# Both edges of the first attention stage in a six-stage transformer kernel: no barriers there, and the first batch of a stage prepared inside the stage before

## The edit

At the first edge the engines no longer wait for the end of `moe0` as a whole. Its last turn now makes the first attention batch: transposes after chunk 23, their two-part split, the value bias rows after chunks 26 and 28, the first query projection after chunk 30 and the first key projection before the last "down" product. The transposes of the three FP4 weights, which stood together after chunk 28, stand after chunks 25, 27 and 29. The attention stage then waits for the last sum of `moe0` on TensorE alone.

Of the first batch's eight value groups four stay in the first pair and go through banks 7, 5 and 6 in turn; the other four go one to a pair in pairs 0 to 3.

At the second edge the last turn of `attn0` prepares the first batch of `moe1`: transposes and split in pair 12, router logits in pair 13, the ranking in pair 14, the routing weights' transposition in pair 15. The first three "up" products, and two chunks on VectorE and ScalarE, stand between the last attention products, and `moe1` begins its loop without them. The preparation functions of an expert stage (`m_prep_...`, `m_up`, `m_chunk`, `m_square`) have the bodies of the inner functions that they replace (`prep_...`, `up`, `chunk`, `square`).

```diff
         ACT_STEP = 6
         PARTS = [1 + CH // 4, CH // 4, 3 * NPR // 4 + NPR // 4, 3]
 
-        def numbered(part):
+        FP4_AT = (2 * CH - 7, 2 * CH - 5, 2 * CH - 3)
+
+        def numbered(part, only=None):
 
             n0 = sum(PARTS[:part])
             return [(n0 + i, bank[7] if part == 3 else bank[(n0 + i) % 4], group)
-                    for i, group in enumerate(weight_groups()[part])]
+                    for i, group in enumerate(weight_groups()[part]) if only in (None, i)]
 
         Q0 = 2 * CH + 1
...
 
+        def first_tensor(pe, host, T, g):
+
+            s = M["attn0"]
+            if g == CH + 7:
+                pe.wait_ge(s["yn"], TPB)
+                for t in range(TPB):
+                    last = nc.tensor.transpose(bank[5][:, t * P:(t + 1) * P], yn[:, t, :], ident[:, :])
+                last.then_inc(s["yT"], 1)
+            if g in (CH + 10, CH + 12):
+                h = (g - CH - 10) // 2
+                pe.wait_ge(load["w1"], 16 * 5)
+                pe.wait_ge(s["lo"], 1)
+                pe.wait_ge(setup["bvc"], h)
+                for p in range(4 * h, 4 * h + 4):
+                    last = nc.tensor.matmul(bank[5][:, p % 4 * P:(p % 4 + 1) * P], bqk[:, p, 2:3].broadcast_to([P, P]),
+                                            ident[:, :], start=p % 4 == 0, stop=p % 4 == 3, skip_group_check=True)
+                last.then_inc(setup["bv"], 1)
+            if g in (CH + 14, G):
+                c = 1 if g == G else 0
+                if c:
+                    pe.wait_ge(setup["hi"], sum(PARTS))
+                else:
+                    pe.wait_ge(setup["bvc"], 2)
+                o = bank[7 if c else 5][:, :]
+                nc.tensor.matmul(o, qkvT_hi[:, c, 0:P], yT_hi[0][:, :], start=True, stop=False)
+                nc.tensor.matmul(o, qkvT_hi[:, c, 0:P], yT_lo[0][:, :], start=False, stop=False)
+                nc.tensor.matmul(o, qkvT_lo[:, c, 0:P], yT_hi[0][:, :], start=False, stop=True)\
+                    .then_inc(s["pk" if c else "pq"], 1)
+
+        def first_scalar(act, host, T, g):
+            s = M["attn0"]
+            if g == CH + 7:
+                act.wait_ge(s["yT"], 1)
+                act.wait_ge(host["u"], T.at(G, CH))
+                nc.scalar.activation(yT_hi[0][:, :], bank[5][:, :], ACT.Copy).then_inc(s["hi"], 1)
+            if g == CH + 14:
+                act.wait_ge(s["pq"], 1)
+                nc.scalar.activation(q2[0][:, :], bank[5][:, :], ACT.Identity, bias=bqk[:, 0, 0:1]).then_inc(s["qe"], 1)
+
+        def first_vector(dve, host, T, g):
+            s = M["attn0"]
+            if g == CH + 8:
+                dve.wait_ge(s["hi"], 1)
+                nc.vector.tensor_tensor(yT_lo[0][:, :], bank[5][:, :], yT_hi[0][:, :].bitcast(F32), ALU.subtract)\
+                    .then_inc(s["lo"], 1)
+            if g in (CH + 10, CH + 12):
+                h = (g - CH - 10) // 2
+                dve.wait_ge(setup["bv"], h + 1)
+                nc.vector.tensor_copy(bv[:, h * S:(h + 1) * S], bank[5][:, :]).then_inc(setup["bvc"], 1)
+            if g == G:
+                dve.wait_ge(s["pk"], 1)
+                nc.vector.tensor_scalar(k2[0][:, :], bank[7][:, :], bqk[:, 0, 1:2], None, ALU.add).then_inc(s["ke"], 1)
...
-                    chunk(T, g, first)
+                    if not (g < 2 and first and name != stages[0]):
+                        chunk(T, g, first)
                     for b, k in prepared(T, g):
...
                         quantise_vector(dve, (g - 3) // 2)
+                    if last and following(name) and following(name)[2] == "attn0":
+                        first_vector(dve, s, T, g)
                     if g == 4 and not first:
                         add_out(T, -1)
                     if g == CH + 4:
                         add_out(T, 0)
-                if name == stages[0] and last:
-                    weights_vector(dve, 3)
+                if last and following(name) and following(name)[2] == "attn0":
+                    first_vector(dve, s, T, G)
                 if last:
...
                 dve.wait_ge(load["x0"], 16)
                 ln_stats(dve, s, Turn(0, 2, base), 0, LINKS)
                 ln_norm(dve, s, Turn(0, 2, base), 0)
-            else:
-                dve.wait_ge(after(name), 1)
-            for part, step in enumerate((prep_lo, prep_sigmoid, prep_rank)):
-                if name == stages[0] and part < 2:
-                    weights_vector(dve, part)
-                if name == stages[0] and part == 1:
-                    dve.wait_ge(load["bias"], 16)
-                if name == stages[0] and part == 2:
-                    dve.wait_ge(setup["tri"], 1)
-                step(Turn(0, 2, base), 0)
-            if name == stages[0]:
+                for part, step in enumerate((prep_lo, prep_sigmoid, prep_rank)):
+                    if part < 2:
+                        weights_vector(dve, part)
+                    if part == 1:
+                        dve.wait_ge(load["bias"], 16)
+                    if part == 2:
+                        dve.wait_ge(setup["tri"], 1)
+                    step(Turn(0, 2, base), 0)
                 weights_vector(dve, 2)
                 dve.wait_ge(load["x"], 16)
...
                     if name == stages[0] and last and g == 3 + 2 * ACT_STEP:
                         act.wait_ge(setup["fq"], ACT_STEP)
                         fp4_weights_step(ACT_STEP).then_inc(setup["fq"], 1)
-                    if name == stages[0] and last and g == G - 4:
-                        weights_scalar(act, 3)
+                    if name == stages[0] and last and g in FP4_AT:
+                        weights_scalar(act, 3, FP4_AT.index(g))
+                    if last and following(name) and following(name)[2] == "attn0":
+                        first_scalar(act, s, T, g)
                 if last:
                     evac(T, 1)
 
-            if name != stages[0]:
-                act.wait_ge(after(name), 1)
-            for part, step in enumerate((prep_hi, prep_exp, prep_wT)):
-                if name == stages[0]:
+            if name == stages[0]:
+                for part, step in enumerate((prep_hi, prep_exp, prep_wT)):
                     weights_scalar(act, part)
...
-                    if name == stages[0] and last and g == G - 4:
-                        weights_tensor(pe, 3)
+                    if name == stages[0] and last and g in FP4_AT:
+                        weights_tensor(pe, 3, FP4_AT.index(g))
+                    if last and following(name) and following(name)[2] == "attn0":
+                        first_tensor(pe, s, T, g)
                 if last:
                     down(T, G - 2, first)
+                    if following(name) and following(name)[2] == "attn0":
+                        first_tensor(pe, s, T, G)
                     down(T, G - 1, first)
                     out_transpose(T, 1)
 
             if name == stages[0]:
                 pe.wait_ge(setup["id"], 2)
-            else:
-                pe.wait_ge(after(name), 1)
-            for part, step in enumerate((prep_transpose, prep_logits, prep_w)):
-                if name == stages[0]:
+                for part, step in enumerate((prep_transpose, prep_logits, prep_w)):
                     weights_tensor(pe, part)
-                step(Turn(0, 2, base), 0)
-            if name == stages[0]:
+                    step(Turn(0, 2, base), 0)
                 pe.wait_ge(setup["lo"], sum(PARTS[:3]))
             steps(pe, 2, body, base, unroll=ahead(name))
...
             n, j = (g - 4) // VG + 1, (g - 4) % VG
-            if (n == 0 and first) or (n == 2 and last_turn):
+            if n == 2 and last_turn:
                 return None
             return n, j
...
 
-            def v_group(T, n, j, use):
+            def v_group(T, n, j, use, o=7):
                 t, half = j % TPB, j // TPB
                 if j == 0:
                     pe.wait_ge(s["lo"], T.of(1, n + 1))
                 pe.wait_ge(s["misc"], use)
                 ts, hs = slice(t * P, (t + 1) * P), slice(half * S, (half + 1) * S)
                 yh, yl = yT_hi[n % 2][:, ts], yT_lo[n % 2][:, ts]
-                nc.tensor.matmul(bank[7][:, :], yh, qkvT_hi[:, 2, hs], start=True, stop=False)
-                nc.tensor.matmul(bank[7][:, :], yh, qkvT_lo[:, 2, hs], start=False, stop=False)
-                nc.tensor.matmul(bank[7][:, :], yl, qkvT_hi[:, 2, hs], start=False, stop=True).then_inc(s["vp"], 1)
+                nc.tensor.matmul(bank[o][:, :], yh, qkvT_hi[:, 2, hs], start=True, stop=False)
+                nc.tensor.matmul(bank[o][:, :], yh, qkvT_lo[:, 2, hs], start=False, stop=False)
+                nc.tensor.matmul(bank[o][:, :], yl, qkvT_hi[:, 2, hs], start=False, stop=True).then_inc(s["vp"], 1)
...
             def body(T, first, last_turn):
-                use = VG - MISC_0 if first else 0
+                use = VG // 2 - MISC_0 if first else 0
...
                     if g == 0 and first:
```

(157 more changed lines are left out.)

81 lines of the change are left out of this document (31 added, 50 removed).

## The program it belongs to

```python
x = x + 0.5 * _L0_ffn_ref(_layernorm(x), ...)   # stage "moe0"
x = x + _L0_attn_ref(_layernorm(x), ...)        # stage "attn0"
x = x + 0.5 * _L0_ffn_ref(_layernorm(x), ...)   # stage "moe1"
x = x + 0.5 * _L1_ffn_ref(_layernorm(x), ...)   # "ffn0"
x = x + _L1_attn_ref(_layernorm(x), ...)        # "attn1"
x = x + 0.5 * _L1_ffn_ref(_layernorm(x), ...)   # "ffn1"

# _L0_ffn_ref: 8 experts of 256 hidden values, the two best of each row count
scores = sigmoid(xf @ gate_w.T)
_, sel = top_k(scores + expert_bias, 2)
for e in experts:
    w_t = sum(where(sel == e, top_scores, 0.0))
    acc += square(relu((xf * w_t) @ w_up[e].T)) @ w_down[e].T

# _L0_attn_ref: 16 heads of 64, softmax over the queries, RMS norm first
normed = x * rsqrt(mean(x * x) + EPS)
q, k, v = split(normed @ W_qkv.T + b_qkv)
scores = where(causal_mask, -inf, einsum('bqhd,bkhd->bhqk', q, k))
attn = softmax(scores, axis=-2)
return einsum('bhqk,bkhd->bqhd', attn, v).reshape(...) @ W_o.T + b_o
```

## Baseline

| what | value |
|---|---|
| time, median of 3 runs | 1347.75 us (1347.27 to 1347.96) |
| the profiled execution's own time | 1352.6 us |
| span of the profiled execution | 1350.7 us |
| TensorE (PE) busy | 1236.6 us, 92% |
| VectorE (DVE) busy | 941.5 us, 70% |
| ScalarE (ACT) busy | 705.2 us, 52% |
| GpSimd (POOL) busy | 334.5 us, 25% |
| TensorE clock granted, mean | 0.968 of full speed |

### Profiler output for the unedited kernel

One profiled execution on the slowest core, in us unless ns is written; L12 is line 12 of the kernel. 1 busy time (PEld: TensorE's weight loads), 2 busy tenths in 40 slices (PEclk: granted clock), 3 DMA queues, 4 the chain that ended last, 5 costly groups with the idle time before them and its releaser, 6 DMA issues. The chain is left out here.

```text
span 1350.7 us, 20832 instructions
## 1 busy us (share of the span) xinstructions
PE 1236.6 (92%) x5882; PEld 769.2 (57%) x5882; DVE 941.5 (70%) x2712; ACT 705.2 (52%) x1825; POOL 334.5 (25%) x391
## 2 busy tenths in 40 slices
PE   4999999789999999999999986999999787987787
PEld 3566666445555555555555544666666466665566
DVE  4666667456777676767676753677776896666896
ACT  3444444346666666666666662454445443556443
POOL 1000001011212121212121110012121686453686
PEclk9999999989999999999999997999999998988899
DMA  8222222000000000000000001222222000000001
GB/s 225 87 79 73 90 80 80 1 1 1 1 1 1 1 1 1 1 1 0 0 1 1 1 1 56 71 87 79 77 73 64 0 1 1 1 1 1 1 24 40
DMA packets 32522, 44.18 MB, mean 33 GB/s; under 512 B 4056, under 2 KB 14496, under 8 KB 32416
## 3 DMA queue, kind: packets, MB, share of 16 engines
q1 hardware_dynamic: 32416, 42.97, 10.8%
HBM read 40.60 MB, written 2.36 MB: 32 GB/s over the span
## 5 line engine op out<-in xcount | busy, mean ns | idle before, releaser
L1237 ACT ACTIVATE arena<-bank,nmax 128x512 f32<-128x512 f32 (+3 forms) x512 | 264.1, 529 | 196.3 <-DVE nmax L1133 196.3
L1133 DVE CUSTOM_DVE_ANT_0 bank<-bank,mask_kq 128x512 f32<-128x512 f32 (+3 forms) x512 | 238.8, 518 | 146.3 <-PE bank L1013 146.0
L773 ACT ACTIVATE hbuf<-tbuf 128x512 f32<-128x512 f32 x256 | 161.0, 631 | 241.4 <-DVE tbuf L653 238.3
L653 DVE SCALAR_TENSOR_TENSOR tbuf<-bank,wb 128x512 f32<-128x512 f32 x256 | 175.3, 690 | 139.2 <-PE bank L882 125.5
L889 PE MATMUL bank<-hbuf,downT 128*128 128x512 f32 x512 | 262.7, 596 | 9.8 <-ACT hbuf L773 9.8
L1013 PE MATMUL bank<-q,k 64*128 64x512 f32 (+3 forms) x1024 | 175.5, 461 | 11.2 <-DVE k L1125 7.5
L880 PE MATMUL bank<-yT_hi,upT_hi 128*128 128x512 f32 x256 | 182.8, 714 | 1.6 <-DVE woT_lo L363 1.6
L1294 POOL TENSOR_TENSOR vscaled<-arena,rinv 128x512 f32<-128x512 f32 x64 | 66.7, 1043 | 437.7 <-DVE rinv L1144 437.7
L1022 PE MATMUL bank<-arena,vscaled 128*64 128x512 f32 (+3 forms) x1024 | 152.8, 441 | 0.3 <-issue 0.3
L1013 PEld LDWEIGHTS bank<-q,k 64*128 64x128 f32 x1024 | 91.6, 188 | 95.6 <-ACT arena L1237 46.9
L1022 PEld LDWEIGHTS bank<-arena,vscaled 128*64 128x64 f32 x1024 | 68.3, 137 | 88.8 <-issue 79.3
(11 more groups left out here) (180 smaller groups left out, 2159.6 us busy)
## 6 DMA issues: line engine op xcount, KB each, us to landing
wb<-w_scratch SPq DMA_DIRECT2D x128, 256.0 KB, 3.2
out_dram<-x_res SPq DMA_DIRECT2D x8, 256.0 KB, 2.3
arena<-in_L_attn_W_qkv_dram SPq DMA_DIRECT2D x3, 512.0 KB, 8.3
arena<-in_L_ffn_w_down_dram SPq DMA_DIRECT2D x1, 1024.0 KB, 9.3
arena<-in_L_attn_W_o_dram SPq DMA_DIRECT2D x1, 512.0 KB, 6.8
x_res<-in_L_attn_x_dram SPq DMA_DIRECT2D x1, 256.0 KB, 2.8
w_scratch<-wT SPq DMA_DIRECT2D x16, 16.0 KB, 1.4
arena<-in_L_ffn_w_down_dram SPq DMA_DIRECT2D x1, 176.0 KB, 3.0
```

Source lines behind the costliest of these rows:

```text
L653: nc.vector.scalar_tensor_tensor(tbuf[g % 3][:, :], bank[g % 3][:, :], 0.0, wb[g // CPE % WBR][:, :], ALU.max, ALU.mult).then_inc(s["t"], 1)
L773: nc.scalar.activation(hbuf[g % 3][:, :], tbuf[g % 3][:, :], ACT.Square).then_inc(s["h"], 1)
L1133: nc.vector.tensor_tensor_reduce(bank[c % 4][:, 0:w], bank[c % 4][:, 0:w], mask_kq[:, 0:w], -1.0, FAR, ALU.add, ALU.min, nmax[g % 2][:, m: ...
L1237: nc.scalar.activation(prob[g % 2][:, h, ROWS[kt]:ROWS[kt + 1]], bank[c % 4][:, 0:S - kt * P], ACT.Exp, scale=-1.0, bias=nmax[g % 2][:, m: ...
```

## Forecast, written ahead of the run

TensorE sets the pace in both expert stages and mostly in attention, but single-bank chains set it at the stage edges. Gains of 2.4 + 9 + 8, about 19.4 us, give 1328 us, range 1320 to 1338; faster 0.94.

## Timing with the edit

Change in run time: -1.6%.

| | before | changed |
|---|---|---|
| time, median | 1347.86 us (1347.27 to 1348.92, 4 runs) | 1325.51 us (1325.06 to 1327.21, 4 runs) |
| span of the profiled execution | 1350.7 us | 1323.1 us |
| PE, DVE, ACT busy | 1236.6, 941.5, 705.2 us | 1224.2, 939.9, 704.4 us |
| mean TensorE clock granted | 0.968 | 0.979 |

The ratio is 0.984 (0.982 to 0.986): 22.4 us faster, 1.7%. In a later comparison the same kernel stood at 1325.84 us beside 1345.30 us, a ratio of 0.985 (0.983 to 0.987). TensorE runs the same 5882 matmuls as before. Of the 27.6 us between the two spans, 15.2 us are TensorE's idle time (114.1 before, 98.9 after); the other 12.4 us are busy time, beside a mean granted clock that rose from 0.968 to 0.979.

A forecast was written before the change was run, and what follows sets the result against it.

The forecast's parts named there:

- The first head pair: Attention start: eight value groups through one bank, about 16 us, become about 6 us; gain 10 us, less about 1 us.
- The first edge: Before first attention scores: 6.1 us preparation goes, its TensorE work returns at full price, 1.3 us waits go; net 2.4 us.
- The second edge: Attention into next expert stage: transposes start near 824.5, not 834.99; gain 10.5 us, less about 2.5 us preparation: 8 us.
- The strongest way to slower: Last pairs: routing work delays exponentials and scores, new waits stall TensorE, giving back over 20 us: 1352 us; slower 0.03.

## Review

### Why the prediction was right, and where its steps were off

The forecast was 1328 us, 19.4 us less, from three parts: 2.4 us at the first edge, 9 us in the first head pair, 8 us at the second edge. The kernel took 1325.51 us, 22.4 us less (ratio 0.984, 0.982 to 0.986).

**Main cause.** Chains of hand-overs from engine to engine, with TensorE waiting, were cut at three places, and the largest, eight value groups through one bank, had nothing to do with a barrier. With only the first batch's eight value groups put back into the first head pair and one bank, the kernel took 1336.05 us: 10.2 us of the gain gone, with both edges still closed. With only the second edge put back it took 1332.92 us (7.1 us), with only the first edge put back 1329.68 us (3.8 us); the changed kernel beside them took 1325.84 us. Each of these times is known to some 3 us (95%), and the stretches of the traces have the same order. Part of the gain is clock: between the two profiled spans (27.6 us apart, as the one of before lay 4.7 us over its median) TensorE's idle time fell by 15.2 us, and its busy time for the same matmuls by 12.4 us, with 0.979 instead of 0.968 granted on average.

**The first head pair.** Step: eight groups at 1.76 us or more each, about 16 us, become about 6 us; gain 10 us, less 1 us because VectorE then sets the pair. The mechanism was right. The pair fell from 21.83 to 11.24 us, and the second pair's scores do wait for VectorE (2.47 us). What was mis-sized is the 6 us: after four groups at 0.7 us it leaves some 0.8 us for each group moved into later pairs, but the third pair took 8.09 us and the fourth 8.55 us both without a group and with one. In the third TensorE had waited 0.40 us for the split of the attention result, and the group filled that wait and the restarts around it. So the gain in the first pair was 10.6 us and not 9. The second pair went from 9.47 to 10.20 us in one execution and to 8.10 us in the other, at another clock after the same wait, so the two pairs together gained 9.9 and 12.0 us. The clock was part of the old chain's cost, but not from the edge: with the edge closed and the groups put back the pair again took 21.63 us, with 0.50 granted (1.2 GHz) in its last 4.5 us. With the four groups that stay put into one bank the pair took 17.64 us, and the kernel 1329.08 us, 3.2 us more than the changed kernel beside it: part of this gain is the three banks, the rest the spreading; no run has the three banks without the spreading. In the Trainium skill, "Perfetto Trace Analysis", section "Optimization Strategy", a gap that keeps repeating on the engine that should be busy can mean too few buffers for the next tile; the trace agrees, with 0.78 to 0.95 us before the second, third and fourth group in one bank and none between the first four in three banks.

**The first edge.** Step: 6.1 us go, 5.0 us of TensorE work return at full price, 1.3 us of FP4 waits go; net 2.4 us. The mechanism was right, the price of the moved work too high: the net was 3.9 us (from the expert stage's last output transposes but one to the first scores 31.85 us became 27.94 us, and 31.81 us with the edge put back). A chunk's period of 1.55 us became 1.99 us with the transposes, 2.45 us with half of the bias rows (twice) and 2.26 us with a projection, and the other projection took 0.7 us: 3.7 us in all. Most of the miss is in the two projections, 1.4 us together where 2.4 us were counted. The durations that were added up overlap: 512-column matmuls of 0.39 to 0.40 us start 0.23 us apart. The Trainium skill, "TensorE: Matmul & The Clock Gate", section "Step-by-step: what each phase is for", says that a matmul drains while the next one fills, so that a stream's spacing is shorter than one matmul's latency; the trace agrees by these two numbers, of which the starts are recorded and the ends modelled by the profile. The FP4 transposes lengthen a chunk by 0.34 us each, together 1.0 us, instead of 2.7 us in one place: 1.7 us saved, where 1.3 us were counted.

**The second edge.** Step: the second batch's transposes move from 834.99 to about 824.5 us, 10.5 us, less 2.5 us for preparation inside the head pairs; 8 us. On the old time axis (the changed kernel reached pair 12 of the last turn, counted from 0, 16.36 us earlier) they start at 808.11 + 16.36 = 824.47 us, and this already holds the preparation's price, which was 1.4 us (pairs 12 to 14 took 25.70 instead of 24.27 us). The forecast had the last attention sum 2.3 us later, for late weight rows; it ended 2.15 us later, but 1.4 us of that are the preparation and only 0.7 us arose from the last pair on. So the step's 2.5 us for the preparation were counted on top of a gain that was net of it. What the step left out cost 1.5 us: TensorE waits 3.98 us for the statistics of the second batch, which stand on VectorE behind the last attention sum, and the chunks after that wait run with 0.50 granted; from the transposes to the router logits it took 7.64 us instead of 6.09 us. By the kernel's code these statistics read rows that the last sum does not write, so only the order on VectorE puts them there; no run moved them. The two misses nearly cancel, which is luck: the whole stretch is 9.0 us shorter in one execution and 7.8 us in the other, against 8 us forecast. In the other the clock fell in the last pair, where eight scores took 2.48 us instead of 1.40 us.

**The strongest way to slower** was that routing work ahead of the masks holds up exponentials and scores in the last pairs. It does: the ranking alone takes 2.2 us of VectorE ahead of the masks of the last pair. But pairs 12 to 14 lost 1.4 us together and the rest up to the last sum 0.7 us, where the chain behind that sum shrank by 12.7 us (16.8 to 4.1 us).

**Left open.** The middle of the attention stage is 1.1 to 1.9 us shorter in each kernel with the first edge closed than in each with it open, mostly through about 0.3 us in each of the same four pairs, which no run explains. The forecast had nothing for it, so these microseconds of the result came by luck. With the value groups alone the time fell by 4.9 to 9.4 us, while the two pairs they touch are 11.2 us shorter in the trace.

### What to carry to other kernels

A barrier at a stage edge is a name for a chain of hand-overs: list the chain's links with what each waits for, and look also behind the barrier, where preparation placed in one lump through one buffer can cost more than the barrier itself (10.2 us here, against 3.8 us for the edge ahead of it). Work moved into a stage that TensorE paces should be priced by how far it lengthens that stage's period (0.44 us for transposes that last 0.66 us), and work moved to where TensorE waits for something else can cost nothing (8.09 us a pair with and without it). After an edge is closed, read which wait ends last now: here 4 us of statistics behind the last sum, and 1.5 us of lower clock after it, are left.

### What the runs showed of the hardware that was not expected

- The granted clock can differ for the same program and the same wait: after a wait of 2.47 us the second head pair ran at 0.50 in one execution and took 10.20 us, and at 1.00 in another and took 8.10 us. At this place a difference of two microseconds between two traces says nothing about a change.
- In three kernels with the first edge open, pairs 5, 17, 33 and 48 of the attention stage (counted from 0) are each about 0.3 us longer than in the kernels with it closed, with the same instructions in the pair. In pairs 5 and 48 it is a gap of 0.4 us on TensorE; the profile names no releaser for it, but for pair 5 of the kernel before, where it names VectorE.
- A ping-pong between TensorE and VectorE through one bank, with idle gaps of only 0.78 us, ran at half clock: 0.50 was granted for 4.5 us on end, and a group took 2.43 us, where it took 1.74 us (1.05 + 0.69) at the pair's start. This is the kernel with the eight value groups put back into the first pair.
